# Turned slot order on TensorE, and a TensorE loop body of four rows

## The chip, the cores and the metric

The kernel runs on one core of a Trainium2 chip. The metric is device time in microseconds (us), as the median of several runs; lower is better. The engines are TensorE (PE: matrix products, with its weight loads shown apart as PEld), VectorE (DVE), ScalarE (ACT), GpSimd (POOL) and SyncE (SP), which issues all DMAs. Each engine works through its own list in order and meets the others at semaphores.

## The reference, cut to what matters

The input is 8 images of 256 channels, 64 by 64. A normalisation over the channels is followed by attention in blocks of 8 by 8 queries, each block against a window of 14 by 14 keys, with 8 heads of 32 and relative position logits. Its result is added to x. Then comes a normalisation over each token and a recurrent layer over the 4096 tokens, whose result is added too.

```python
t1 = ln_c(x); q, k, v = wq @ t1, wk @ t1, wv @ t1
attn = softmax(mask(q * SCALE @ k_window.T + rel_height + rel_width))
x = x + w_out @ (attn @ v_window) + b_out
u = ln_t(tokens(x))
for t in range(4096):                       # h = c = 0 before
    i = sigmoid(u[t] @ U_i + b_i + h @ V_i)
    o = sigmoid(u[t] @ U_o + b_o + h @ V_o)
    g = tanh(u[t] @ U_c + b_c + h @ V_c)
    c = h * c + i * g                       # the f gate is not used
    h = o * tanh(c)
out = x + h
```

## The kernel before

There are two stages: attention, up to about 3000 us, and the recurrent layer, from about 3040 us to the end. The change touches only the first.

Attention goes through 64 rows of blocks (8 images, 8 rows of 8 blocks). A row has 8 units (`UNITS`): unit u is two neighbouring blocks with four of the heads. A unit passes through these steps:

- `scores` (PE, L546): 16 quarter-array matmuls into two PSUM banks, which hold one unit;
- `largest` (DVE, L945), then `weigh` on ACT (L813): four exponentials with their sums;
- `invert_sums` (DVE, L951) and `divide_probs` (POOL, L1159);
- `turn_probs` (PE, L556): eight transposes into two banks, copied by `keep_turned` on ACT (L820, first half) and on DVE (L956, second half);
- `weigh_values` (PE, L574): 32 matmuls with the values; `keep_result` (DVE, L961) after each second unit.

Beside the units, each row of the pipeline runs work for its neighbours. For row n+3 it runs the first normalisation: `sum1` (POOL, L1120), `mean1` (PE, L434), `centre1`, `square1`, `var1` (PE, L439), `floor1`, `invert1` (POOL, L1150), `spread1` (PE, L446), `scale1`. For row n+2 it runs the projections `keys`, `values`, `queries` (PE, L485 and L503), two halves each. For row n+1 it runs `relate` (PE, L522 and L526), the position logits, with `place_relative` (DVE, L936) and `place_queries` (ACT, L803). For row n-1 it runs `output` (PE, L485) and `residual` (DVE, L969), and for row n-2 the second normalisation (`sum2` to `scale2`, POOL L1127 to L1155). All six matmuls of the normalisations go through one PSUM bank, and the projections, `relate` and `output` share two, `MISC_A` and `MISC_B`, so the order of these steps is written out by hand in a function `step` of each engine.

On PE a slot u is: `scores(n, u)`, a piece of work, `weigh_values` of unit u-3, a second piece of work, `turn_probs` of unit u-2. The pieces of work are, by slot: `mean1` and `keys 0`; `mean2` and `keys 1`; `values 0` and `values 1`; `queries 0` and `queries 1`; `relate 0` and `var1` with `var2`; `spread1` and `output 0`; `relate 1` alone; `spread2` and `output 1`. `sum1` of row n+4 comes last in POOL's row, and `mean1` of the same data is the first work of PE's next row.

`all_rows` runs four rows straight, then a loop over two rows at a time (28 passes), then four rows straight. All engines use it.

Of the kernel before, what the change touches and what calls it, by code (L numbers as in the profile page):

```python
# [75 lines left out]
def metaformer(nc, x, wq, wk, wv, wo, b_out, rel_y, rel_x, U, V, bias, ident_d, mean_d, onehot_d, mask_d, out):  # L76
    ctx = ExitStack()
    with ctx:
# [350 lines left out]
        def _(pe):  # L429
# [58 lines left out]
            def keys(n, m):  # L488

                if m == 0:  # L490
                    pe.wait_ge(xn_ready, count(n, 1, 1))
                    await_(pe, r_evac, count(n, HEADS, -HEADS))
                else:
                    await_(pe, t_ready, count(n, 2, -6))
                project((MISC_A, MISC_B)[m], w_k, m, lambda kt: xn[:, kt, :]).then_inc(k_ready, 1)

            def values(n, i):

                pe.wait_ge(k_evac, count(n, 2, i + 1))
# [7 lines left out]
            def queries(n, m):  # L507
                pe.wait_ge(v_evac, count(n, 2, m + 1))
                project((MISC_A, MISC_B)[m], w_q, m, lambda kt: xn[:, kt, :]).then_inc(q_ready, 1)

            def relate(n, odd, ahead=True):

                if odd == 0:
                    await_(pe, q_evac, count(n, 2, 3 if ahead else 2), 2 * ROWS)
                else:
                    pe.wait_ge(r_evac, count(n, HEADS, HEADS // 2))
                qv = q_b[n[1] % 2].rearrange("p g (o r c x) -> p g o r c x", o=2, r=BLK, c=BLK)
# [62 lines left out]
            def output(n, m):  # L580

                if m == 0:
                    pe.wait_ge(o_evac, count(n, DUOS, DUOS))
                    await_(pe, q_evac, count(n, 2, 8), 2 * ROWS)
                else:
                    pe.wait_ge(t_ready, count(n, 2, 1))
                project(MISC_B, w_o, m, lambda kt: o_b[n[1] % 2][:, kt, :].rearrange("p (x r c) -> p r x c", x=NB, r=BLK))\
                    .then_inc(y_ready, 1)

            def step(n):  # L590
                before, past, after, ahead, far = row(n, -1), row(n, -2), row(n, 1), row(n, 2), row(n, 3)
                def weigh_late(u):
                    if u >= 3:
                        weigh_values(n, u - 3)
                    elif exists(before):
                        weigh_values(before, u + UNITS - 3)

                def turn_late(u):
# [4 lines left out]

                scores(n, 0)
# [7 lines left out]
                scores(n, 1)  # L612
                if exists(past):
                    mean2(past)
                weigh_late(1)
                if exists(ahead):
                    keys(ahead, 1)
                turn_late(1)

                scores(n, 2)  # L620
                if exists(ahead):
                    values(ahead, 0)
                weigh_late(2)
                if exists(ahead):
                    values(ahead, 1)
                turn_late(2)

                scores(n, 3)
                if exists(ahead):
                    queries(ahead, 0)  # L630
                weigh_late(3)
                if exists(ahead):
                    queries(ahead, 1)
                turn_late(3)

                scores(n, 4)
                if exists(after):
                    relate(after, 0)
                weigh_late(4)
# [4 lines left out]
                turn_late(4)  # L644

                scores(n, 5)
                if exists(far):
                    spread1(far)
                weigh_late(5)
                if exists(before):  # L650
                    output(before, 0)
                turn_late(5)

                scores(n, 6)
                if exists(after):
                    relate(after, 1)
                weigh_late(6)
                turn_late(6)

                scores(n, 7)  # L660
                if exists(past):
                    spread2(past)
                weigh_late(7)
                if exists(before):
                    output(before, 1)
                turn_late(7)
# [25 lines left out]
            all_rows(pe, step)  # L692
            end, past = (0, ROWS - 1), (0, ROWS - 2)
            weigh_values(end, UNITS - 3)
            turn_probs(end, UNITS - 2)
            mean2(past)
            weigh_values(end, UNITS - 2)
            turn_probs(end, UNITS - 1)
            var2(past)
            weigh_values(end, UNITS - 1)  # L700
            spread2(past)
            for m in range(G):
                output(end, m)
# [66 lines left out]
        def _(act):  # L770
            copy = nc.scalar.activation

            def keep_keys(n, m):
                await_(act, k_stored, count(n, 16))
                act.wait_ge(k_ready, count(n, 2, m + 1))
                copy(k_st[:, m, :], ps[:, (MISC_A, MISC_B)[m], :], ACT.Copy, scale=SCALE).then_inc(k_evac, 1)
# [45 lines left out]
            def step(n):  # L822
                before, after, ahead = row(n, -1), row(n, 1), row(n, 2)
                for u in range(UNITS):
                    if u >= 3:
                        keep_turned(n, u - 3)
                    elif exists(before):
                        keep_turned(before, u + UNITS - 3)
# [3 lines left out]
                    if u in (0, 1) and exists(ahead):  # L832
                        keep_keys(ahead, u)
                    if u == 2 and exists(ahead):
                        keep_values(ahead, 0)
                        keep_values(ahead, 1)
                    if u == 3 and exists(ahead):
                        keep_queries(ahead, 0)
                        keep_queries(ahead, 1)
# [507 lines left out]
```

## Time and profile before

| what | value |
|---|---|
| median of 3 runs | 4669.51 us (4665.8 to 4677.31) |
| the profiled execution | 4672.46 us, span 4670.6 us |
| PE busy | 4430.0 us, 95% of the span |
| ACT, DVE, POOL busy | 2697.3, 2371.9, 1810.6 us |
| DMA | 486.09 MB, mean 104 GB/s |
| mean granted clock of PE | 0.981 |

The span is the time from the first instruction to the last. PE's busy time is modelled: a matmul's end is reckoned, so consecutive groups overlap by some hundredths of a microsecond, and the difference between two starts is the surer figure. The granted clock is a share of full speed: 1.00 is 2.4 GHz and 0.50 is 1.2 GHz. An idle time in square brackets stands ahead of the instruction that ended it, with the work that the profile holds for the releaser; where that work had long been done, it was something else.

### The profile page before, as it was taken

What the parts mean: (1) busy time and instruction counts of PE and PEld (TensorE: products, weight loads), DVE (VectorE), ACT (ScalarE), POOL (GpSimd) and SP (SyncE); (2) the same over time, 40 slices, a digit from 0 to 9 for tenths busy, and PEclk for the clock granted to TensorE, in tenths of its full rate; (3) what the DMA queues carried; (4) which work ended last, traced back from release to release, by engine and by line L of the source; (5) the groups of instructions that cost most, each with busy time, mean ns of one, the idle gap of its engine ahead of it and who ended that gap; (6) DMA issues with size and microseconds to landing.
All of it is one profiled execution on the core that took longest, in us unless ns stands there. A gap on an engine that the chain in (4) does not pass through costs nothing. (4 is left out here: it accounts for less than half of the span.)

```text
span 4670.6 us, 138361 instructions
## 1 busy us (share of the span) xinstructions
PE 4430.0 (95%) x52160; PEld 3414.7 (73%) x52160; DVE 2371.9 (51%) x4046; ACT 2697.3 (58%) x7799; POOL 1810.6 (39%) x1173
## 2 busy tenths in 40 slices
PE   5999999999999999999999999799999999999998
PEld 3666666666666666666666666589999999999997
DVE  1556565665656565656566565523333333333333
ACT  3666666666666666666666666444444444444443
POOL 2444454545455444444454544411122222222222
PEclk8999999999999999999999999999999999999999
DMA  4445444545454454544454544520120220220200
GB/s 128 116 127 123 127 125 124 126 126 130 120 130 125 126 126 126 125 124 125 125 128 124 130 119 122 132 114 0 72 94 13 108 108 0 108 108 0 108 36 36
DMA packets 737431, 486.09 MB, mean 104 GB/s; under 512 B 548858, under 2 KB 683002, under 8 KB 733308
## 3 DMA queue, kind: packets, MB, share of 16 engines
q1 hardware_dynamic: 737020, 479.59, 36.7%
q8 instruction: 383, 6.28, 0.6%
q14 instruction: 28, 0.23, 0.0%
HBM read 310.92 MB, written 168.57 MB: 103 GB/s over the span
## 5 line engine op out<-in xcount | busy, mean ns | idle before, releaser
L1159 POOL TENSOR_TENSOR arena<-arena 128x784 f32<-128x784 f32 x512 | 765.3, 1495 | 1351.5 <-DVE arena L951 1350.5
L813 ACT ACTIVATE arena<-ps,arena 128x196 f32<-128x196 f32 x2048 | 840.4, 422 | 446.4 <-DVE arena L945 446.4
L870 ACT ACTIVATE arena<-ps,gate_bias 128x128 f32<-128x128 f32 x1824 | 569.9, 363 | 849.2 <-PE ps L726 849.2
L726 PEld LDWEIGHTS ps<-arena 128*128 128x128 f32 x7296 | 862.3, 192 | 18.1 <-DVE arena L1060 1.8
L726 PE MATMUL ps<-arena 128*128 128x128 f32 x7296 | 863.8, 275 | 1.9 <-DVE arena L1060 1.6
L717 PE MATMUL ps<-arena 128*128 128x256 f32 x3648 | 839.7, 380 | 11.7 <-issue 11.7
L485 PE MATMUL ps<-arena 128*128 128x512 f32 x1536 | 773.9, 627 | 3.7 <-DVE arena L919 2.8
L717 PEld LDWEIGHTS ps<-arena 128*128 128x128 f32 x3648 | 671.4, 191 | 91.1 <-issue 12.0
L556 PEld LDWEIGHTS ps<-arena 128*98 128x98 f32 x4096 | 462.6, 129 | 183.7 <-issue 168.0
L803 ACT ACTIVATE arena<-arena 32x512 f32<-32x512 f32 x512 | 577.7, 1128 | 9.6
L1052 DVE TENSOR_TENSOR arena<-arena 128x256 f32<-128x256 f32 x304 | 129.3, 425 | 837.4 <-ACT arena L870 837.4
L945 DVE TENSOR_REDUCE arena<-ps 128x4 f32<-128x784 f32 x512 | 497.8, 972 | 104.2 <-PE ps L546 101.0
L556 PE MATMUL ps<-arena 128*98 128x128 f32 x4096 | 539.8, 275 | 0.0
L1214 POOL TENSOR_TENSOR arena<-arena 128x1024 f32<-128x1024 f32 x64 | 190.2, 2971 | 874.0 <-DVE arena L1060 874.0
L546 PE MATMUL ps<-arena 64*64 64x196 f32 x8192 | 474.2, 347 | 54.9 <-ACT arena L803 41.8
L956 DVE COPY arena<-ps 98x512 f32<-98x512 f32 x512 | 353.6, 691 | 333.3 <-PE ps L556 321.3
L820 ACT ACTIVATE arena<-ps 98x512 f32<-98x512 f32 x512 | 304.7, 595 | 261.8 <-PE ps L556 261.8
L485 PEld LDWEIGHTS ps<-arena 128*128 128x128 f32 x1536 | 265.7, 192 | 246.2 <-issue 213.9
L574 PEld LDWEIGHTS ps<-arena 98*32 98x32 f32 x16384 | 258.9, 111 | 220.8 <-issue 211.1
L936 DVE TENSOR_TENSOR arena<-ps,arena 32x512 f32<-32x512 f32 x512 | 351.9, 687 | 131.1 <-PE ps L526 119.1
L813 ACT ACTIVATION_READ_ACCUMULATOR arena<-ps,arena 128x1 f32 x2048 | 417.0, 204 | 0.0
L546 PEld LDWEIGHTS ps<-arena 64*64 64x64 f32 x8192 | 271.8, 135 | 167.2 <-issue 152.3
(58 smaller groups left out, 4303.2 us busy)
## 6 DMA issues: line engine op xcount, KB each, us to landing
arena<-v_scratch SPq DMA_DIRECT2D x1024, 98.0 KB
arena<-in_x SPq DMA_DIRECT2D x128, 512.0 KB, 4.3
arena<-k_scratch SPq DMA_DIRECT2D x256, 225.5 KB, 3.8
arena<-tn_scratch SPq DMA_DIRECT2D x9, 4096.0 KB, 21.4
k_scratch<-arena SPq DMA_DIRECT2D x64, 512.0 KB, 3.8
v_scratch<-arena SPq DMA_DIRECT2D x64, 512.0 KB, 4.5
t_scratch<-arena SPq DMA_DIRECT2D x256, 128.0 KB, 4.2
tn_scratch<-arena SPq DMA_DIRECT2D x256, 128.0 KB, 3.3
```

The source lines that it names most:

```text
L485: last = mm(ps[:, bank, :], w[:, kt, m * P:(m + 1) * P], rhs(kt), start=(kt == 0), stop=(kt == G - 1))
L546: last = mm(ps[Q * par:Q * par + Q, S_BANK + hl, 256 * a:256 * a + KEYS], q_a[n[1] % 2][dims, pair, i, Q * hl:Q * hl + Q], keys_of(k_line[ ...
L556: last = nc.tensor.transpose(ps[0:KH, PT_BANK + kh, P * s:P * s + P], probs[u % BUFS][:, s, KH * kh:KH * kh + KH], ident)
L717: mm(dst[:, m], w_u[:, k, kt, P * m:P * m + P], src[:, kt], start=(m == 0 and kt == 0), stop=False, skip_group_check=True)
L726: last = mm(ps[:, 3 * (r // 2 % 2) + k, lo:lo + COLS], w_h[:, k, kt, P * m:P * m + P], prev[:, kt, :], start=False, stop=(m == G - 1 and k ...
L803: copy(dst.rearrange("p (x o) q -> p o x q", o=2), q_b[n[1] % 2][lo:lo + D, g, :].rearrange("p (o q x) -> p o x q", q=Q, o=2), ACT.Copy)\
L813: last = copy(probs[u % BUFS][:, s, :], ps[:, S_BANK + s // 2, 256 * (s % 2):256 * (s % 2) + KEYS], ACT.Exp, bias=nmx[u % BUFS][:, s:s + 1 ...
L870: last = nc.scalar.activation(gate[k][:, COLS * m:COLS * m + COLS], ps[:, 3 * (r // 2 % 2) + k, COLS * (G * (r % 2) + m):COLS * (G * (r % ...
L936: tt(to_all[to:to + D, :, a, odd::2, Q * hl:Q * hl + Q], ps[lo:lo + D, MISC_A, :].rearrange("p (g q x) -> p g x q", g=G, x=NB // 2), far.u ...
L945: nc.vector.tensor_reduce(nmx[u % BUFS], s, AX_X, ALU.max, negate=True).then_inc(mx_ready, 1)
L956: cp(p_t[u % 2][0:KH, 1].rearrange("p l q -> p (l q)"), ps[0:KH, PT_BANK + 1, :]).then_inc(pt1_evac, 1)
L1159: nc.gpsimd.tensor_tensor(probs[u % BUFS], probs[u % BUFS], rc[u % BUFS].unsqueeze(2).to_broadcast([P, HPG, KEYS]), ALU.mult)\
```

## The change

PE's slot becomes `turn_probs` of unit u-2, the work, `scores(n, u)`, `weigh_values` of unit u-2. The work is dealt out anew: `spread2` (now of row n-3) and `relate 0`; `mean1` and `keys 0`; `keys 1` and `values 0`; `mean2` and `values 1`; `relate 1`; `var1`, `var2` and `output 0`; `queries 0` and `queries 1`; `spread1` and `output 1`. Both halves of `keys` use `MISC_B`. ACT, DVE and POOL get their lists in the order that goes with it: on DVE `largest` comes last in a unit, and the inversion of the sums of unit u-1 and the copy of the turned scores of unit u-2 come before it; POOL divides unit u-1 in unit u, adds `sum2` in unit 2 and `sum1` in unit 6. PE's loop takes four rows a pass (14 passes); the other engines keep two. SP's list is as it was. The diff, cut to its core:

```diff
             def keys(n, m):
                 if m == 0:
                     pe.wait_ge(xn_ready, count(n, 1, 1))
-                    await_(pe, r_evac, count(n, HEADS, -HEADS))
+                    await_(pe, t_ready, count(n, 2, -6))
                 else:
-                    await_(pe, t_ready, count(n, 2, -6))
-                project((MISC_A, MISC_B)[m], w_k, m, lambda kt: xn[:, kt, :]).then_inc(k_ready, 1)
+                    pe.wait_ge(k_evac, count(n, 2, 1))
+                project(MISC_B, w_k, m, lambda kt: xn[:, kt, :]).then_inc(k_ready, 1)
...
             def step(n):                                     # PE
-                scores(n, 0)
-                if exists(far):
-                    mean1(far)
-                weigh_late(0)
-                if exists(ahead):
-                    keys(ahead, 0)
-                turn_late(0)
...
+                turn_next(0)
+                if exists(late):
+                    spread2(late)
+                if exists(after):
+                    relate(after, 0)
+                scores(n, 0)
+                weigh_next(0)
+
+                turn_next(1)
+                if exists(far):
+                    mean1(far)
+                if exists(ahead):
+                    keys(ahead, 0)
+                scores(n, 1)
+                weigh_next(1)
...
-            all_rows(pe, step)
+            for n in range(4):
+                step((0, n))
+            with pe.Fori(1, ROWS // 4 - 1) as quarter:
+                for n in range(4):
+                    step((quarter * 2, n))
+            for n in range(4):
+                step((ROWS // 2 - 2, n))
...
             def step(n):                                     # DVE
+                    if u >= 2:
+                        keep_turned(n, u - 2)
+                    if u >= 1:
+                        invert_sums(n, u - 1)
+                    if u == 0 and exists(late):
+                        scale2(late)
...
+                    largest(n, u)
...
             def step(n):                                     # POOL
+                    if u == 2 and exists(past):
+                        sum2(past)
+                    if u == 6 and exists(next_far):
+                        sum1(next_far)
+                    if u >= 1:
+                        divide_probs(n, u - 1)
-                if exists(row(n, 4)):
-                    sum1(row(n, 4))
```

## Rows read from the trace of the kernel before

**Rows 1.** Stage table: stretch; us, busy (x count) of PE, PEld, DVE, ACT, POOL; PEclk; DMA
```profile
1500.00:2000.00 500.00, 477.38 (x7022) 322.48 (x7021) 299.71 (x475) 331.84 (x958) 246.70 (x174) 0.98 0.50 126
```

**Rows 2.** Waits of PE, 1000 to 2000 us: waiter, releaser: us, times, longest
```profile
PE ps L546 <- ACT arena L803: 17.5, 11, 1.8
PE ps L434 <- POOL arena L1120: 14.9, 12, 1.3
PE ps L446 <- POOL arena L1155: 10.3, 16, 0.7
```

**Rows 3.** Timeline of PE, start and us: `scores(n, 0)`, 56 rows apart
```profile
268.95 0.89 PE L546 MATMUL ps<-arena 64*64 64x196 f32 x16
...
2845.00 0.89 PE L546 MATMUL ps<-arena 64*64 64x196 f32 x16
```

**Rows 4.** Timeline of PE: the starts of two neighbouring rows
```profile
1512.56 1.12 PE L434 MATMUL ps<-arena 128*128 128x512 f32 x2 [1.34 <-POOL arena L1120]
...
1553.63 1.98 PE L485 MATMUL ps<-arena 128*128 128x512 f32 x4
1555.45 1.04 PE L556 MATMUL ps<-arena 128*98 128x128 f32 x8
1558.04 0.90 PE L546 MATMUL ps<-arena 64*64 64x196 f32 x16 [1.55 <-ACT arena L803]
```

**Rows 5.** Timeline of all engines before the second of these row starts
```profile
1552.12 0.69 DVE L956 COPY arena<-ps 98x512 f32<-98x512 f32 x1
...
1553.05 0.65 PE L574 MATMUL ps<-arena 98*32 98x64 f32 x32
...
1553.72 1.41 DVE L936 TENSOR_TENSOR arena<-ps,arena 32x512 f32<-32x512 f32 x2
```

**Rows 6.** DMA queues, 1554 to 1556 us: packets, MB, share
```profile
q8 instruction: 1, 0.02, 3.7%
```

**Rows 7.** Timeline of PE: relate to var; a slow row; the next row's spread1
```profile
1535.31 1.15 PE L522 MATMUL ps<-arena 128*64 128x64 f32 x32
...
1537.32 0.65 PE L574 MATMUL ps<-arena 98*32 98x64 f32 x32
1537.90 1.95 PE L439 MATMUL ps<-arena 128*128 128x1 f32 x16
...
1541.06 1.59 PE L546 MATMUL ps<-arena 64*64 64x196 f32 x16
1542.57 1.11 PE L446 MATMUL ps<-arena 128*128 128x128 f32 x4
...
1588.67 0.62 PE L446 MATMUL ps<-arena 128*128 128x128 f32 x4 [0.74 <-POOL arena L1155]
```

**Rows 8.** Stage table of single stretches of 3 us
```profile
1540.00:1543.00 3.00, 3.00 (x26) 1.93 (x24) 2.25 (x6) 1.72 (x2) 2.10 (x3) 0.54 0.35 98
...
3007.00:3010.00 3.00, 0.18 (x2) 0.18 (x2) 0.36 (x1) 0.00 (x0) 2.63 (x2) 1.00 0.37 79
3010.00:3013.00 3.00, 1.46 (x40) 1.28 (x40) 0.49 (x2) 0.00 (x0) 0.83 (x1) 0.73 0.89 376
```

**Rows 9.** Timeline of PE, prologue (projection halves) and last row (scores, weigh)
```profile
77.51 3.60 PE L485 MATMUL ps<-arena 128*128 128x512 f32 x8
80.95 1.02 PE L434 MATMUL ps<-arena 128*128 128x512 f32 x2
...
2983.88 0.90 PE L546 MATMUL ps<-arena 64*64 64x196 f32 x16 [0.93 <-ACT arena L813]
2984.70 0.65 PE L574 MATMUL ps<-arena 98*32 98x64 f32 x32
```

**Rows 10.** Timeline of all engines: one unit from scores to division
```profile
1522.24 0.89 PE L546 MATMUL ps<-arena 64*64 64x196 f32 x16
...
1526.11 0.18 DVE L951 RECIPROCAL arena<-arena 128x4 f32<-128x4 f32 x1 [1.93 <-ACT arena L813]
...
1526.37 1.49 POOL L1159 TENSOR_TENSOR arena<-arena 128x784 f32<-128x784 f32 x1 [3.75 <-DVE arena L951]
```

More of the change, by code:

```diff
@@ L590, in step, with turn_next @@
             def step(n):
[L591 to L598, printed above, removed]
+                before, past, late = row(n, -1), row(n, -2), row(n, -3)
+                after, ahead, far = row(n, 1), row(n, 2), row(n, 3)
+                def turn_next(u):
                     if u >= 2:
@@ L643, in step @@
                     var2(past)
-                turn_late(4)
+                if exists(before):
+                    output(before, 0)
                 scores(n, 5)
+                weigh_next(5)
+                turn_next(6)
+                if exists(ahead):
+                    queries(ahead, 0)
+                    queries(ahead, 1)
+                scores(n, 6)
+                weigh_next(6)
+                turn_next(7)
                 if exists(far):
                     spread1(far)
[L649 to L663, printed above, removed]
                 if exists(before):
                     output(before, 1)
-                turn_late(7)
+                scores(n, 7)
+                weigh_next(7)
             def normalise(n):
@@ L691, in _ @@
             pe.wait_ge(q_evac, 4)
-            all_rows(pe, step)
-            end, past = (0, ROWS - 1), (0, ROWS - 2)
-            weigh_values(end, UNITS - 3)
+            for n in range(4):
[5 more added lines that the diff above has]
+                step((ROWS // 2 - 2, n))
+            end, past, late = (0, ROWS - 1), (0, ROWS - 2), (0, ROWS - 3)
             turn_probs(end, UNITS - 2)
-            mean2(past)
+            spread2(late)
             weigh_values(end, UNITS - 2)
             turn_probs(end, UNITS - 1)
+            mean2(past)
+            weigh_values(end, UNITS - 1)
+            output(end, 0)
             var2(past)
-            weigh_values(end, UNITS - 1)
+            output(end, 1)
             spread2(past)
-            for m in range(G):
-                output(end, m)
             mean2(end)
@@ L775, in keep_keys @@
                 act.wait_ge(k_ready, count(n, 2, m + 1))
-                copy(k_st[:, m, :], ps[:, (MISC_A, MISC_B)[m], :], ACT.Copy, scale=SCALE).then_inc(k_evac, 1)
+                copy(k_st[:, m, :], ps[:, MISC_B, :], ACT.Copy, scale=SCALE).then_inc(k_evac, 1)
             def keep_values(n, i):
@@ L855, in _ @@
             end = (0, ROWS - 1)
-            for u in range(3):
-                keep_turned(end, UNITS - 3 + u)
+            for u in range(2):
+                keep_turned(end, UNITS - 2 + u)
             act.wait_ge(tn_stored, 64 * ROWS)
@@ L1001, in step @@
                             floor2(past)
-                    if u in (4, 6):
-                        keep_result(n, (u - 4) // 2)
                         if exists(after):
-                            place_relative(after, (u - 4) // 2, range(1, 2))
-                    if u == 5 and exists(far):
+                            place_relative(after, 1, range(2, HPG))
+                    if u == 7 and exists(far):
                         scale1(far)
-                    if u == 7 and exists(past):
-                        scale2(past)
+                    largest(n, u)
             def normalise(n):
@@ L1023, in _ @@
             all_rows(dve, step)
[L1024 to L1025 removed]
+            end, past, late = (0, ROWS - 1), (0, ROWS - 2), (0, ROWS - 3)
             residual(past, 1)
@@ L1028, in _ @@
             keep_turned(end, UNITS - 2)
+            invert_sums(end, UNITS - 1)
+            scale2(late)
+            keep_turned(end, UNITS - 1)
             centre2(past)
-            keep_turned(end, UNITS - 1)
             keep_result(end, 3)
+            residual(end, 0)
             floor2(past)
+            residual(end, 1)
             scale2(past)
-            for m in range(G):
-                residual(end, m)
             centre2(end)
```

128 lines of the change are left out of this document (72 added, 56 removed).

## The prediction

> **What bounds the kernel now.** I read the stage table first. Between 1500 and 2000 us TensorE (PE) is busy 477.38 of 500 us at a granted clock of 0.98 [rows 1]; no other engine is above two thirds. So attention is paced by PE's program order, and an edit pays where it removes a hole in that order, a slow stretch of the clock, or a dear change from one kind of matmul to the next. The second view is the list of PE's waits. It has three entries for 1000 us [rows 2]. To turn them into a price for one row of blocks, take the start of `scores(n, 0)` at 268.95 and 56 rows later at 2845.00: (2845.00 - 268.95) / 56 = 46.0 us a row [rows 3]. 1000 us are 21.7 rows, so the waits cost 17.5 / 21.7 = 0.81, 14.9 / 21.7 = 0.69 and 10.3 / 21.7 = 0.47 us a row.
>
> Third, the timeline says what each is. The 1.34 us hole is `mean1`, the second step of a row, waiting for `sum1` (L1120), which POOL runs last in the row before [rows 4]. The 1.55 us hole before `scores(n, 0)` [rows 4] comes in every second row only. It is put down to ACT L803, but what it needs had ended: the last two `place_relative`, which give the score weights their last rows, at 1553.72 + 1.41 = 1555.13, while PE was still turning until 1555.45 + 1.04 = 1556.49 [rows 4, 5]. One row in two is the loop's period, and an instruction block was fetched between 1554 and 1556 [rows 6]: I read this hole as the jump back of PE's loop. In those rows it also covers the wait for `sum1`. The third hole, 0.74 us, is `spread1` waiting for POOL's power (L1155), one slot after the `var` step [rows 7].
>
> **What the change removes.** PE's slot u was scores(u), work, weigh(u-3), work, turn(u-2); it becomes turn(u-2), work, scores(u), weigh(u-2). `sum1` moves to POOL's unit 6 and `mean1` to slot 1, over two slots later: the 0.69 us goes, with nothing late behind it. `spread1` goes from one slot behind `var1` to two (slot 7 after slot 5): the 0.47 goes. `weigh` behind `spread2` now starts 0.24 us after a DVE copy that ended at 1552.12 + 0.69 = 1552.81 [rows 5], so it waits too, some 0.2 us a row. In the new order every weigh has a work step and the scores between it and its turn: 0.2 goes. Together -1.36 us a row.
>
> **The jump back.** 27 jumps become 13. The holes do not halve with them, since the hole is what is left of the fetch after PE's queued work runs out. The sequencer could pass the weigh of the old last slot only when DVE's copy let it, about 1553.05 [rows 5], and PE restarted at 1558.04 [rows 4]: fetch and restart take up to 5.0 us, of which 3.4 were covered by weigh, output half and turn. In the new order weigh is last before the jump. It is let go by ACT's copy of the turned scores, about 1.6 us before the row ends (slot 7 of the walk below, 4.7 - 3.1), and it lasts 0.6. So the new hole lies between 1.6 (nothing changes) and 5.0 - 0.6 = 4.4 us; with 1.6 us of cover it is 3.4, and I take 3.6. 13 x 3.6 = 47 us against 17.5 / 21.7 x 60 = 48: about 0 for the whole kernel; ends -27 and +9.
>
> The Trainium skill ("Runtime: NRT & Kernel Launch", Instruction fetch mechanics) says that a taken branch whose target is outside the pages held must fetch it by DMA before execution goes on, and that PE holds 2048 instructions. The block of [rows 6] agrees with it. "TensorE: Matmul & The Clock Gate" (its table of specifications) gives PE a queue of 64; weigh is 32 loads and 32 matmuls, so by that rule the jump is met only as weigh begins, the hole is 4.4 us (an estimate), and the sum below comes out 10 us higher.
>
> **Junctions.** The matmuls themselves are the same. Two pairs of projection halves now stand back to back (keys 1 and values 0, queries 0 and 1). Eight such matmuls in a row took 80.95 - 77.51 = 3.44 us, 1.72 a half [rows 9]; ahead of a turn a half takes 1555.45 - 1553.63 = 1.82 [rows 4]: -0.1 each. Weigh straight behind scores costs nothing new: there scores took 2984.70 - 2983.88 = 0.82 from start to start [rows 9], their own 0.89 less an overlap of 0.07, which stands between weigh and `var` too (1537.90 - 1537.32 = 0.58, with 0.65 of its own [rows 7]). Turn to work and work to scores do not occur at full speed in the trace. There are 16 such junctions a row; the nearest (half to half, half to turn) differ by 0.10. Bounds -1.0 and +0.8 us a row; I take -0.3, nearest to the back-to-back row, as most sides use the whole array.
>
> **The clock.** In some rows the granted clock fell to half behind the `var` step (0.54 over 1540 to 1543 [rows 8]); there scores took 1.59 against 0.90 us and the spread 1.11 against 0.62 [rows 4, 7], 1.2 us, and with the turn before them, an estimate, some 1.5 us a drop. In the new order `var` has a turn before and an output half behind it, where weigh and half-array `relate` stood before it: I take half of these drops away. But a hole of 3 us was followed by the lower level before: PE ran 0.18 of 3 us from 3007, and from 3010 the clock was 0.73 [rows 8]. I expect a drop after each jump, 13 x 1.5 = 20 us. A mean clock of 0.98 [rows 1] is 2% of the 2760 us of 60 rows, 55 us, of which half goes, so -27 + 20 is about 0 for two figures as rough as these; ends -55 and +80.
>
> **New waits.** The new order ties turn(u) closer to its chain: scores start at 1522.24, DVE's reciprocal at 1526.11, POOL's division ends at 1526.37 + 1.49 = 1527.86 [rows 10], plus the 0.24 that PE took behind DVE [rows 5]: 5.85 us from scores to turn. PE gives it scores 0.82, weigh 0.58 and the whole next slot. A slot is turn 1.04 - 0.07 = 0.97 [rows 4], its work, scores and weigh. With 2.01 for `relate` (1537.32 - 1535.31), 1.8 for `var` [rows 7], 1.82 for a projection half or 1.72 back to back, 1.0 for a mean and 0.55 for a spread (1.12 and 0.62 of their own [rows 4, 7]), slots 0 to 7 come to 4.9, 5.2, 5.9, 5.2, 4.4, 6.0, 5.9 and 4.7 us: only slot 4, that of `relate(1)` (4.4 + 1.4 = 5.8), is short, by 0.05; the others have 0.25 to 1.55 to spare. The exponentials free the score banks just before the reciprocal, 3.87 us after scores begin, under the shortest slot. ACT's copy of turned scores waits for them, from 3.87 - 1.40 = 2.47 us into the next slot, and if it takes DVE's 0.69 [rows 5] ends 3.1 to 3.2 in; weigh comes 4.4 - 0.6 = 3.8 us in at the earliest. DVE's moved steps (`place_relative`, `centre`, `scale`) end before the slot's scores, in slots 1 and 4 by no more than 0.1. POOL's squares end before the next division. On SP, `store_norm` comes with the later `scale2` at the same point of a row as before, ahead of the loads of x, keys and values, which are wanted a third of a row later. I add 0.1 us a row; ends 0 and +0.5. If a cover fails, turn waits at the head of its slot, with the whole of PE behind it.
>
> The tail: `weigh` and `output` of the last row no longer queue behind `var2`; -3 us. The recurrent stage is untouched.
>
> **The sum.** -0.69 - 0.47 - 0.2 - 0.3 + 0.1 = -1.56 us a row, times 60 = -94; jump 0, clock 0, tail -3: -97. On the profiled execution, 4670.6 - 97 = 4574 us in the span. Its own time, 4672.46, is 3 us over the median of the runs, 4669.51; for the median this gives **4572 us**, 2.1% less.
>
> **Rivals.** (a) The jump back stays as well covered as now (1.6 us a hole) and leaves the clock alone: 27 + 20 us better, 4525. For it: the old loop covers most of its fetch. Against it: weigh at the end has only 0.6 us of work. (b) The clock drops in every row behind `var` as well as after each jump: 60 x 1.5 = 90 us in place of 27, 4635; if the jump's drops are twice as long, 4655. The Trainium skill ("TensorE: Matmul & The Clock Gate", Part 1) states that idling lowers the clock; [rows 8] agrees. (c) Slower than before: the chain to turn is longer in the new order by 1 us (DVE or POOL not free when its turn comes, since reciprocal and division now stand behind the copy of the turned scores). Then slots 0, 1, 3, 4 and 7 make turn wait 0.55, 0.25, 0.25, 1.05 and 0.75 us: 2.85 a row in place of the 0.1, net +1.2, 60 x 1.2 = +72: 4742. It decides from about 0.75 us on, where the waits eat up the 1.56. For it: five slots have no more than 0.75 us of margin. Against it: in the walk no engine is late by over 0.1. (d) The change does not do what it says, and the waits on `sum1` and the power come back elsewhere: +1.16 x 60 = +70, 4642. Against it: both have over a slot of slack.
>
> **How the numbers follow.** Forecast 0.55 (own range 4535 to 4610), (a) 0.15, (b) 0.12, (c) 0.12, (d) 0.06. A change of 0.3% is 14 us, about what a measurement of this kernel can tell from none. The first three and most of (d) are faster by more: 0.84; same 0.05, from small versions of (c) and the end of (b); slower 0.11. The range from (a)'s 4510 to 4655 leaves out (c) and the ends of the others.
>
> **What would show it.** Right: no PE wait on L1120 or L1155; some 13 holes before `turn_probs` of a row, 3 to 4.4 us long, each with a block of instructions, and the lower clock behind them; a row of about 44.4 us. Wrong: PE waiting on L1159 at the head of slots (c); holes of 1.6 us (a); a clock below 0.98 over the rows (b).

## The result and the profile after

The changed kernel takes 4491.51 us in the median (4489.79 to 4492.07), against 4670.8 us for the kernel before in the same comparison: a ratio of 0.9615, 95% interval 0.9598 to 0.9631. That is 179 us less where 97 were forecast, and outside the range, on the fast side. The profiled execution of after took 4489.79 us.

The head of the page of after, and the stage table of the stretch of [rows 1] (same columns):

```profile
span 4488.0 us, 138471 instructions
PE 4325.6 (96%) x52160; PEld 3407.4 (76%) x52160; DVE 2378.2 (53%) x4046; ACT 2673.1 (60%) x7799; POOL 1809.2 (40%) x1173
```

```profile
1500.00:2000.00 500.00, 488.13 (x7469) 342.08 (x7470) 323.41 (x510) 349.05 (x1024) 260.28 (x184) 0.99 0.53 134
```

The number of PE's matmuls that fit into these 500 us rose from 7022 to 7469, by 6.4%, while its busy time rose by 10.75 us, 2.3%. So only a part of the gain is idle time removed: the same matmuls also follow each other faster. The list of PE's waits, 1000 to 2000 us, has two entries where [rows 2] had three (waiter, releaser: us, times, longest):

```profile
PE ps L565 <- issue: 21.8, 6, 4.3
PE ps L535 <- issue: 0.2, 1, 0.2
```

No wait on another engine is left. L565 is `turn_probs`, the first work of a row, and "issue" means that PE itself had nothing to run: this is the jump back, 21.8 / 6 = 3.6 us each. `scores` (L555 now) of two rows, 56 rows apart, as in [rows 3]:

```profile
261.40 0.90 PE L555 MATMUL ps<-arena 64*64 64x196 f32 x16
...
2670.07 0.89 PE L555 MATMUL ps<-arena 64*64 64x196 f32 x16
```

(2670.07 - 261.40) / 56 = 43.01 us a row in place of 46.00, 2.99 less; the forecast was 1.56 less. Over the 56 rows that is 167 us, the rest of the span's 182.6 lies in the first rows (row 4 starts 7.55 us earlier) and in the last ones (7.67 us). Now the row itself. First PE's timeline of before in the row of [rows 4] (start, us, engine, line; x is the number of matmuls), then the same kinds of work in after:

```profile
1513.62 0.65 PE L574 MATMUL ps<-arena 98*32 98x64 f32 x32
...
1516.02 1.04 PE L556 MATMUL ps<-arena 128*98 128x128 f32 x8
1516.99 0.89 PE L546 MATMUL ps<-arena 64*64 64x196 f32 x16
...
1523.07 1.99 PE L503 MATMUL ps<-arena 128*128 128x256 f32 x8
1524.99 0.65 PE L574 MATMUL ps<-arena 98*32 98x64 f32 x32
```

```profile
1511.66 1.02 PE L434 MATMUL ps<-arena 128*128 128x512 f32 x2
1512.52 1.88 PE L485 MATMUL ps<-arena 128*128 128x512 f32 x4
1514.33 0.89 PE L555 MATMUL ps<-arena 64*64 64x196 f32 x16
...
1515.74 1.08 PE L565 MATMUL ps<-arena 128*98 128x128 f32 x8
1516.65 1.88 PE L485 MATMUL ps<-arena 128*128 128x512 f32 x4
1518.37 1.89 PE L506 MATMUL ps<-arena 128*128 128x256 f32 x8
1520.19 0.89 PE L555 MATMUL ps<-arena 64*64 64x196 f32 x16
```

Read from start to start. A mean (L434) took 1513.62 - 1512.56 = 1.06 us with `weigh` behind it [rows 4], and takes 0.86 with a projection half behind it. The first half of the values (L503) took 1.92 with `weigh` behind it; a half takes 1.72 with another half behind it and 1.81 or 1.82 with `scores` behind it. A turn took 0.97 ahead of `scores` and takes 0.91 ahead of whole-array work. Summed over a row with the medians of the rows, before and after: eight turns 7.78 and 7.43, two means 2.11 and 1.72, eight projection halves 14.77 and 14.41, two spreads 1.13 and 0.97, `var` 1.81 and 1.71: 1.36 us of junctions. `scores` (0.82) and `weigh` (0.58) take what they took.

A row of after without a jump takes 41.53 us, the same to 0.01 us in most rows. The quickest rows of before, without a jump and at full clock, take 43.94; less 0.74 for the wait of `spread1` and 0.23 for that of `weigh` behind `spread2`, they have 1.44 more, which agrees with the 1.36. With 1.40 for the junctions the two means split as follows: before 46.00 = 41.53 + 1.40 dearer junctions + 2.21 holes (`mean1` 0.71, `spread1` 0.48, `weigh` behind `spread2` 0.23, the jump 0.79) + 0.86 lower clock; after 43.01 = 41.53 + 0.85 jump + 0.63 lower clock. The clock's share is what is left over, with short stops in it. The 0.23 are the 0.79 from `spread2` to `weigh` less the 0.56 from `spread1` to `weigh`, where nothing waits.

A jump in after, on PE's timeline and in the stage table of the same place:

```profile
1457.41 0.65 PE L583 MATMUL ps<-arena 98*32 98x64 f32 x32
1461.27 1.94 PE L565 MATMUL ps<-arena 128*98 128x128 f32 x8 [3.21 <-issue]
```

```profile
1458.00:1461.00 3.00, 0.06 (x5) 0.00 (x0) 1.51 (x3) 1.73 (x8) 0.00 (x0) 0.90 0.37 111
1461.00:1464.00 3.00, 2.73 (x13) 2.36 (x14) 0.75 (x2) 1.59 (x2) 0.00 (x0) 0.50 0.50 142
```

`weigh` runs, PE is empty for 3.21 us, and then the granted clock is 0.50, the 1.2 GHz level: the turn takes 1.94 us of busy time in place of 1.08.

### The profile page after: what moved, and what is told of

Read it like the earlier page. It is cut to its first block, busy times and chain, and to the rows that moved or that the text cites. A ratio compares the mean times of both kernels' runs of the same rounds, so it can differ in the third digit from the quotient of the medians.

```text
span 4488.0 us, 138471 instructions
## 1 busy us (share of the span) xinstructions
PE 4325.6 (96%) x52160; PEld 3407.4 (76%) x52160; DVE 2378.2 (53%) x4046; ACT 2673.1 (60%) x7799; POOL 1809.2 (40%) x1173
## 4 chain that ended last, share of the span: by engine, by line
PE 95%; issue 2%; POOL 1%; DVE 1%; ACT 1%; POOLq 0%; ACTq 0%; DVEq 0%
PE ps L742 18%; PE ps L733 18%; PE ps L485 15%; PE ps L565 12%; PE ps L555 9%; PE ps L583 6%; PE ps L506 5%; PE ps L531 3%; PE ps L535 3%; PE ps L434 2%; PE ps L439 2%; PE ps L446 1%; ACT arena L829 0%; POOL arena L1187 0%; DVE arena L965 0%
## 5 line engine op out<-in xcount | busy, mean ns | idle before, releaser
L485 PE MATMUL ps<-arena 128*128 128x512 f32 x1536 | 730.3, 605 | 6.7 <-DVE arena L939 2.8
L565 PE MATMUL ps<-arena 128*98 128x128 f32 x4096 | 565.4, 282 | 52.4 <-issue 47.6
L565 PEld LDWEIGHTS ps<-arena 128*98 128x98 f32 x4096 | 434.0, 129 | 102.1 <-issue 49.6
L555 PEld LDWEIGHTS ps<-arena 64*64 64x64 f32 x8192 | 264.9, 132 | 272.6 <-issue 250.4
L555 PE MATMUL ps<-arena 64*64 64x196 f32 x8192 | 459.4, 339 | 12.9 <-ACT arena L829 12.7
L583 PE MATMUL ps<-arena 98*32 98x64 f32 x16384 | 335.4, 222 | 1.3 <-ACT arena L836 1.3
```

The costliest lines, as they stand in the source:

```text
L485: last = mm(ps[:, bank, :], w[:, kt, m * P:(m + 1) * P], rhs(kt), start=(kt == 0), stop=(kt == G - 1))
L555: last = mm(ps[Q * par:Q * par + Q, S_BANK + hl, 256 * a:256 * a + KEYS], q_a[n[1] % 2][dims, pair, i, Q * hl:Q * hl + Q], keys_of(k_line[ ...
L565: last = nc.tensor.transpose(ps[0:KH, PT_BANK + kh, P * s:P * s + P], probs[u % BUFS][:, s, KH * kh:KH * kh + KH], ident)
L583: last = mm(ps[D * j:D * j + D, O_BANK, lo:lo + Q], v_t[n[1] % 2][0:KH, 2 * duo + par, kh, D * h:D * h + D], p_t[u % 2][0:KH, kh, slot, Q ...
```

## Experiments

### The two halves of the change, and no loop at all

Four kernels separate the order of the slots from the loop of PE: the new order with the old loop of two rows, the old order with a loop of four rows, and both orders with PE's 64 rows written straight, without a loop.

New order, loop of two rows:

```diff
-            for n in range(4):
-                step((0, n))
-            with pe.Fori(1, ROWS // 4 - 1) as quarter:
...
+            all_rows(pe, step)
```

> The changed kernel with PE's loop put back to two rows a pass: 27 jumps back instead of 13, all else as changed. Theory: with weigh last before the jump each jump costs a hole of about 3.7 us and a clock drop of about 2 us behind it, 5.8 us in all (a jump row of the changed kernel takes about 47.3 us against 41.53 for a straight one). So 14 jumps more give +81 us: 4572 us. Rival, a jump is worth the 1.6 us hole of the kernel before and no drop: +22 us, 4514 us.

Old order, loop of four rows:

```diff
-            all_rows(pe, step)
+            for n in range(4):
+                step((0, n))
+            with pe.Fori(1, ROWS // 4 - 1) as quarter:
+                for n in range(4):
+                    step((quarter * 2, n))
+            for n in range(4):
+                step((ROWS // 2 - 2, n))
```

> The kernel before with only PE's loop changed to four rows a pass. Theory: half of the jumps go, but in each of those rows mean1 then waits 1.34 us for sum1 where the jump's 1.6 us hole had covered that, so 14 x 0.2 to 0.3 = 3 to 4 us are gained and the verdict is the same time: 4665 us. Rival, the longer body is the main source of the gain: a jump is worth as much as in the changed kernel, 14 x 5.8 = 81 us: 4590 us.

New order, no loop (old order, no loop: the same lines in the kernel before):

```diff
+            for n in range(ROWS):
+                step((0, n))
```

> The changed kernel with no loop on PE at all: the 64 rows stand one behind the other, no jump back. Theory: 13 x 5.8 us go, 4416 us, with all rows at 41.5 us and hardly a clock drop left. Rival, the fetch of straight code falls behind or the jumps cost only the old 1.6 us: 4470 us or more.

> The kernel before with no loop on PE: 64 rows one behind the other, the old slot order. Theory: the jumps' holes go, but mean1 then waits for sum1 in every row, rows of 45.35 us plus the clock drops behind var: 27 x 0.3 to 0.6 = 8 to 16 us gained, 4655 to 4664 us; against the changed kernel without a loop the new order alone is then worth some 250 us, more than 4 us a row. Rival, a good part of the change's gain is the loop: 4600 us or less.

Measured, median us and ratio to the kernel before with its 95% interval:

| PE's loop | old order | new order |
|---|---|---|
| two rows, 27 jumps | 4670.5 (before) | 4604.74, 0.986 [0.9836, 0.9885] |
| four rows, 13 jumps | 4695.15, 1.0052 [1.0029, 1.0075] | 4491.51, 0.9615 [0.9598, 0.9631] |
| no loop | 4657.04, 0.9977 [0.9961, 0.9992] | 4406.96, 0.9437 [0.9414, 0.946] |

Read down the columns. In the old order the 27 jumps cost 14 us in all, and half as many in a longer loop cost 38, where the forecast (4665) and its rival had both expected a gain. In the new order 27 jumps cost 198 us, 7.3 each, and 13 cost 85, 6.5 each. Read across: without any loop the order alone is worth 4657 - 4407 = 250 us; with the loop of two rows 66 of them are left, and the loop of four rows wins 113 back, together the 179 of the change. By itself the order is worth 66 us, and the longer loop costs 25.

Why the jumps cost nothing in the old order is in the list of waits, 1000 to 2000 us, of the old order without a loop:

```profile
PE ps L434 <- POOL arena L1121: 32.4, 22, 1.5
PE ps L446 <- POOL arena L1156: 10.5, 15, 0.7
```

Against 14.9 us in 12 waits [rows 2] `mean1` now waits for `sum1` in each row, 22 times, and the sum of 32.4 equals the 17.5 and 14.9 of [rows 2] together: the jump hid a wait that was as long. In the new order that wait is gone and the jump stands bare. In the new order with the loop of two rows the list begins with

```profile
PE ps L565 <- issue: 47.4, 11, 4.7
...
```

and 47.4 / 11 = 4.3 us a hole. The forecast of 4572 for this kernel and its rival of 4514 both missed. The forecast took 5.8 us, hole and lower clock together, for each of 14 more jumps; measured are 113 / 14 = 8.1. The hole is 4.37 us in the mean of the 27 jumps, not 3.7, and short stops inside `relate` add 12.4 us in all; the rest was not separated.

### The junctions

Two trials put `weigh` of the old order behind the turn, so that it no longer follows the work; one in slots 0 to 6, one in slots 1 to 5 only:

```diff
-                weigh_late(0)
                 if exists(ahead):
                     keys(ahead, 0)
                 turn_late(0)
+                weigh_late(0)
...
```

> The kernel before with one part alone: in slots 0 to 6 weigh_late stands behind turn_late, so that it meets the next scores (both in quarters of the array) and the two pieces of work meet each other (both on the whole array). Slot 7, the loops and all other engines stay. Theory, the gain beyond the forecast is the dear change between whole-array and part-array matmuls: about 1.1 us a row from junctions and up to 0.4 us from a shorter wait of spread1, which now has weigh ahead of it: 60 x 1.5 = 90 us, 4580 us, with mean 0.86 us instead of 1.06 and the first projection half 1.72 instead of 1.92 from start to start. Rival, junctions are worth the 0.3 us of the forecast or less, and the rest came from the jumps and the clock: at most 40 us, 4630 us.

> The kernel before with weigh_late behind turn_late in slots 1 to 5 alone; slots 0, 6 and 7 keep the old order, so that keep_result in DVE's unit 0, centre1 behind it and the weigh behind spread2 are not made late. Theory (junctions between whole-array and part-array work are dear): the junction savings stay, 0.2 each for the two pairs of projection halves, 0.2 for mean2, 0.1 for keys 1, 0.2 for spread1 and output 0, 0.9 us a row, and the new waits of the first attempt go: 60 x 0.9 = 54 us, 4615 us. Rival, the reordering costs as much in waits wherever it is done: 4670 us or more.

Measured: 4711.11 us, ratio 1.0086 [1.0063, 1.0108], and 4671.17 us, 0.9995 [0.9982, 1.0007]. The forecasts of 4580 and 4615 failed; for the second trial the rival (4670 or more, as much is lost in waits) came true. The junctions did get cheaper, as PE's timeline of the first shows:

```profile
1499.77 3.72 PE L503 MATMUL ps<-arena 128*128 128x256 f32 x16
1503.33 1.04 PE L556 MATMUL ps<-arena 128*98 128x128 f32 x8
```

The pair of values takes 1503.33 - 1499.77 = 3.56 us with nothing between, where the two took 1.92 + 1.83 = 3.75 before. But the list of waits, 1000 to 2000 us, now has

```profile
PE ps L434 <- issue: 20.9, 21, 1.0
PE ps L574 <- DVE arena L956: 15.2, 22, 0.8
```

`mean2` waits 1.0 us in each row, since DVE's `centre1` queues behind a `keep_result` that waits for the later `weigh`, and `weigh` itself waits for the copy of the turned scores. PE's waits in these 1000 us add up to 84.7 us in the first trial and 64.5 in the second, against 42.7 in [rows 2]. So in the old order the cheaper junctions are paid back in waits, and these trials don't give the price of the junctions. A kernel without waits can, and the new order without a loop has none worth the name (0.7 us in 1000). There the works of slots 1, 2, 5 and 6 were parted, the first left ahead of `scores` and the second put behind it, so that `weigh` follows a work again in four of eight slots:

```diff
-                    values(ahead, 0)
                 scores(n, 2)
+                if exists(ahead):
+                    values(ahead, 0)
                 weigh_next(2)
...
```

(as well `mean1` behind `scores(n, 1)`, `output 0` behind `scores(n, 5)` and `queries 1` behind `scores(n, 6)`; ACT copies values 0 and queries 1 behind its exponentials.)

> The changed kernel without a loop on PE (4407 us, rows of 41.53 us without a wait), with the work of slots 1, 2, 5 and 6 split around scores, so that four scores are no longer next to weigh and eight steps change between whole-array and part-array work once more (two of ACT's copies move behind the exponentials to go with it; nothing is added or left out). Theory (each such change costs 0.1 to 0.2 us): mean1 0.2, keys 1 and values 0 0.2, var and output 0 0.2, queries 0.2 more, 0.8 us a row without a wait on PE: rows of 42.3 us, 60 x 0.8 = 48 us, 4455 us. Rival, the order of the pieces costs nothing by itself and the gain is in the waits: 4407 us.

Measured: 4452.95 us, ratio 0.9532 [0.9516, 0.9548], 46 us more than the 4406.96 of the same kernel unparted, and no wait but one of 0.5 us in 1000. PE's timeline, two places:

```profile
1535.42 1.12 PE L434 MATMUL ps<-arena 128*128 128x512 f32 x2
1536.48 0.65 PE L583 MATMUL ps<-arena 98*32 98x64 f32 x32
...
1540.62 1.99 PE L506 MATMUL ps<-arena 128*128 128x256 f32 x8
1542.54 0.65 PE L583 MATMUL ps<-arena 98*32 98x64 f32 x32
```

A half takes 1.92 us and a mean 1.06 as soon as `weigh` stands behind them, as in the kernel before. The row is 42.21 us where it was 41.53, with the same matmuls. So it is the neighbour that sets the price: eight changes of neighbour a row make 0.69 us in the mean, with as few stretches of lower clock (three in the 56 rows of either kernel) and without waits. The forecast (4455) was right. The run prices these eight; that the whole 1.36 us are junctions rests on the times from start to start above.

### The clock behind var

In the new order without a loop, `var1` and `var2` were put behind `relate`; in the order before, they had `relate` and one `weigh` ahead of them:

```diff
                 if exists(after):
                     relate(after, 1)
+                if exists(far):
+                    var1(far)
+                if exists(past):
+                    var2(past)
                 scores(n, 4)
```

> The changed kernel without a loop on PE (4407 us, 3 clock drops in 56 rows), with var1 and var2 moved from ahead of output 0 in slot 5 to behind relate 1 in slot 4, as in the kernel before, where half-array relate work stood ahead of them. Theory (a drop comes where var follows a stretch of little whole-array work): drops come back in about half of the rows, 30 x 1.5 = 45 us, 4452 us. Rival, the drops of the kernel before came from the holes in PE's work and not from the place of var: 4407 us.

Measured: 4453.95 us, ratio 0.9534 [0.9517, 0.955]; 47 us for one move of two steps. Not all of it is the clock: rows without a drop take 41.75 us in place of 41.53, 0.22 more, which is 13 us in 60 rows. Its timeline behind `var`, and the stage table there:

```profile
1507.98 1.95 PE L439 MATMUL ps<-arena 128*128 128x1 f32 x16
1509.86 0.90 PE L555 MATMUL ps<-arena 64*64 64x196 f32 x16
...
1511.27 1.95 PE L565 MATMUL ps<-arena 128*98 128x128 f32 x8
1513.01 2.72 PE L485 MATMUL ps<-arena 128*128 128x512 f32 x4
```

```profile
1508.00:1511.00 3.00, 3.00 (x56) 2.67 (x58) 0.86 (x2) 0.86 (x1) 1.17 (x1) 1.00 0.44 149
1511.00:1514.00 3.00, 3.00 (x35) 2.34 (x24) 2.20 (x4) 2.04 (x9) 0.00 (x0) 0.55 0.14 33
```

The granted clock falls to 0.55 in the stretch behind, without an idle moment of PE ahead of it (busy 3.00 of 3.00), and turn and half take 1.95 and 2.72 us of busy time in place of 1.08 and 1.88. It does so in 24 of 56 rows, in the same place of the row. Before, 22 of 56 rows had it; after has two, and the new order without a loop three. What stands around `var` thus decides: with the half-array `relate` ahead of it and `scores` behind it the lower clock follows in two rows of five, with a turn ahead and an output half behind almost never.

Neither neighbour does it alone, as other runs show. The kernel with the parted works has a turn ahead of `var` and `scores` behind it (start to start 1.78 us):

```profile
1511.27 1.84 PE L439 MATMUL ps<-arena 128*128 128x1 f32 x16
1513.05 0.89 PE L555 MATMUL ps<-arena 64*64 64x196 f32 x16
```

The lower clock follows in three of its 56 rows. The two trials with `weigh` behind the turn have `relate` straight ahead of `var` and a turn behind it, and show it there in four and two rows. Which stretch of work around `var` makes the clock fall stays open: the kernel before also had a turn behind `var`, with `relate` and `weigh` ahead, and fell in 22.

### The jump and what stands behind it

The old order with a loop of four rows had a longer hole than with two: 2.79 us in the mean against 1.63. In the trace of the old order with four rows two instruction blocks are fetched between 1563.5 and 1568 us, ahead of a restart at 1569.90, not one as in [rows 6] (packets, MB, share of the DMA engines' time):

```profile
q8 instruction: 2, 0.03, 5.0%
```

The same kernel with 128 further instructions (increments of a semaphore that nobody waits for) ahead of the rows, so that the loop lies elsewhere in the program:

```diff
+            for _ in range(128):
+                pe.sem_inc(passed, 1)
```

> The kernel before with PE's loop of four rows (which was slower than the kernel before), and 128 single semaphore increments on PE ahead of the rows, which move the loop by half a block of instructions. Theory: the longer hole of the four-row loop (3 us against 1.6) comes from a second block, the one past the loop's end, that is fetched just before the block at its start; moved by half a block the two no longer meet, the hole is 1.6 us again, and the time that of the kernel before plus some 5 us of increments: 4670 us. Rival, a longer body always costs a longer hole: 4695 to 4700 us.

Measured: 4686.89 us, ratio 1.0024 [1.0015, 1.0034]; row 4 starts at 286.2 us and not at 267.7, so the increments cost 18.5 us ahead of the loop (the forecast of 4670 allowed some 5), and the rest is 4668 us. The hole fell to 1.81 us in the mean, and in the same stretch, ahead of a restart at 1569.28, there is one block:

```profile
q8 instruction: 1, 0.02, 1.3%
```

So the place of the loop in the program is worth a microsecond of hole a jump there, and 4695 - 4668 = 27 us in all, two a jump: the lower clock follows 11 of the 13 jumps in the first kernel and 4 of 13 in the second. In the first, the two blocks start within 1.1 us of each other at 11 jumps (holes of 2.5 us and more); at the other two they lie 1.4 and 2.0 us apart, and the holes are 1.65 and 1.40.

In the new order the jump was given more work ahead of it: in the last row of a pass, `output 1` moves from ahead of `scores` to behind `weigh`, the last work before the jump (1.8 us):

```diff
-                if exists(before):
+                if exists(before) and n[1] < 3:
                     output(before, 1)
                 scores(n, 7)
                 weigh_next(7)
+                if exists(before) and n[1] >= 3:
+                    output(before, 1)
```

> The changed kernel, with output 1 of the last row of a loop pass behind scores and weigh instead of ahead of them, so that PE still has a projection half in its queue when the jump back is met. Theory (the hole is the fetch less the queued work): the hole shrinks by 1.7 us, from 3.7 to about 2.0, and less of the clock drop is seen: 13 x 1.8 = 23 us and up to 10 more, less 13 x 0.2 for the dearer junctions: 4465 us. Rival, the hole is set by where the loop lies in the blocks of instructions and not by the queued work: 4494 us.

Measured: 4494.32 us, ratio 0.9613 [0.9594, 0.9631]: no gain, where 4465 were forecast. PE's timeline at one jump:

```profile
1452.75 0.89 PE L555 MATMUL ps<-arena 64*64 64x196 f32 x16 [1.06 <-ACT arena L831]
...
1458.27 1.08 PE L565 MATMUL ps<-arena 128*98 128x128 f32 x8 [2.12 <-issue]
...
1461.70 0.92 PE L531 MATMUL ps<-arena 128*64 128x64 f32 x25 [1.54 <-issue]
```

The hole did shrink to 2.12 us (2.0 in the mean of 13). But PE stops again inside `relate`, here ahead of its eighth matmul, and does so behind each jump: 13 times, 0.5 to 2.9 us, 24.7 us in all (in after such stops add up to 3 us). And the last `scores` of the pass waits 1.06 us for exponentials, since PE comes to it 1.8 us earlier. The 13 x 1.7 = 22 us won at the hole are lost in these two, 22 us more of stops and 14.8 us of waits; less time at the lower clock (37.5 us in the 56 rows, 71.7 in after) makes up for the rest. An instruction block is fetched between 1459 and 1460.5, behind the restart and ahead of the second stop:

```profile
q8 instruction: 1, 0.02, 3.9%
```

The second stop ends 2.39 us after that block starts, and at each of the 13 jumps it ends 2.2 to 2.7 us after a block starts. So it reads as a wait for the block, and then the place of the loop must move it. The loop was entered one row later, so that all of it lies one row of PE's program further on (644 matmuls and as many weight loads, not the 130 instructions that the expectations name), once with this cover and once in the kernel after:

```diff
-            for n in range(4):
+            for n in range(5):
                 step((0, n))
             with pe.Fori(1, ROWS // 4 - 1) as quarter:
-                for n in range(4):
+                for n in range(1, 5):
                     step((quarter * 2, n))
-            for n in range(4):
+            for n in range(1, 4):
                 step((ROWS // 2 - 2, n))
```

> The kernel after with output 1 of the last row of TensorE's loop body put behind scores and weigh, as in the run that gave 4494 us, but the loop is entered one row later (five rows straight, 14 passes of four, three rows behind), so that all of the loop lies some 130 instructions further on in TensorE's program. In the earlier run the hole behind each jump fell from 3.7 to 2.0 us, but relate 0, the first work behind it, stood 1.5 to 2.9 us more at the same matmul, the nineteenth behind the jump, for the next block of instructions. Theory (that second stall belongs to where the restart lies in its block of instructions): the hole stays at 2.0 us, the stall inside relate 0 goes, 13 x 1.9 us, some 25 us, are gained: 4468 us. Rival (after a jump the instructions come no sooner wherever the loop lies, so that what the cover gives ahead is taken behind): 4494 us.

> The kernel after, only with the loop entered one row later (five rows straight, 14 passes of four, three rows behind), so that TensorE's loop lies some 130 instructions further on. Theory (the hole behind a jump is set by the jump; the place of the loop moves only the short stalls of 0.3 to 0.7 us inside relate 0 that a few passes show): 4484 to 4491 us, hole 3.7 us. Rival (the place of the loop sets how long each jump takes, as in the old order, where a shift of 128 instructions took the hole from 2.8 to 1.8 us): 4467 us or lower with a hole of 2.7 us, or 4515 and more with one of 4.7 us.

Measured: 4464.49 us, ratio 0.9551 [0.9536, 0.9567], with the cover, and 4485.84 us, 0.9602 [0.9586, 0.9618], without it. The waits of the first, 1000 to 2000 us, and one of its jumps:

```profile
PE ps L565 <- issue: 10.2, 5, 2.7
PE ps L555 <- ACT arena L831: 5.3, 5, 1.1
...
```

```profile
1665.39 1.08 PE L565 MATMUL ps<-arena 128*98 128x128 f32 x8 [1.45 <-issue]
1666.30 0.60 PE L446 MATMUL ps<-arena 128*128 128x128 f32 x4
1666.83 1.15 PE L531 MATMUL ps<-arena 128*64 128x64 f32 x32
1667.82 1.10 PE L535 MATMUL ps<-arena 128*64 128x64 f32 x32
```

The hole stays at 1.9 us in the mean, `relate` runs through, no stop over 0.2 us is left inside it at any jump, and 30 us are won against the same cover in the old place, as forecast (4468). Without the cover the place alone leaves the hole at 3.5 us and is worth 6 us, within the spread of the two measurements. So in the new order the cover alone and the place alone gave nothing that can be told from none, and both together 27 us. That the cover alone moves the stop to the next block is the reading that fits the traces.

The fastest of all is the new order without a loop on PE, 4406.96 us, which beats both kernels; of those with a loop it is the last one with the cover, 4464.49.

## Why the prediction was wrong, by its own steps

**The step that failed: "Junctions", -0.3 us a row.** It measured -1.36 from start to start and -1.44 as a remainder, -1.4 in round figures, outside even its own bound of -1.0. Of the 1.43 us a row by which the sum missed, this is 1.1, over 60 rows 66 of the 82 us. The direction was right and the bound came from the wrong place: it was reckoned from the 0.10 by which two junctions of projection halves differ, for sixteen new junctions, and what the old ones cost was not asked. The trace of before had it. `weigh` behind a half made it 1.92 where [rows 9] have 1.72 for the same half, and behind a mean 1.06. Both stand in the timeline, and the change takes `weigh` away from behind all such work.

The rows show a pattern: work on parts of the array costs something when it is entered from whole-array work (`weigh` behind a half 0.20, `scores` or a turn, which uses 98 of the 128 columns, behind a half 0.10), and nothing more when it is left (`weigh` takes 0.58 before a turn, before a half and before `scores`). Whether the change of tile size or the weight loads that go with it sets the price was not tried. The Trainium skill ("TensorEngine Tiling (Array Packing)", Key Properties) says that changing the tiling mode, and not just the tile, drains TensorE. The rows agree where whole-array work ends, and show no such cost from `scores` (64 by 64) to `weigh` (98 by 32), 0.82 us as from `scores` to a half.

**The clock, 0 taken, some -0.2 us a row measured** (0.86 to 0.63, both remainders). "Half of these drops" behind `var` was too few: they fell from 22 to 2 in 56 rows. The other half held: one drop behind each of the 13 jumps. The run with `var` behind `relate` shows that the place of `var` brings the drops back.

**The waits, -1.36 taken, -1.42 measured.** No PE wait on `sum1` or on POOL's power is left, and the `weigh` behind `spread2` gave 0.23 where 0.2 was taken.

**The jump back, 0 taken, +0.06 us a row measured.** 13 holes, 3.2 to 4.3 us, mean 3.66 against the 3.6 taken, and 0.85 us a row in place of 0.79. The working held in its kind. ACT's copy that lets the last `weigh` go, at the jump shown above, is

```profile
1455.73 0.61 ACT L836 ACTIVATE arena<-ps 98x512 f32<-98x512 f32 x1
```

It ends at 1456.34, and PE restarts at 1461.27, 4.93 us later, of which 1.73 were covered by the work still queued (forecast 5.0 and 1.6). In the mean of the 13 jumps it is 5.39 us, above the forecast's upper bound, so part of the closeness of 3.6 to 3.66 is luck. The estimate by the Trainium skill ("TensorE: Matmul & The Clock Gate", its table of specifications), 4.4 us, lies above all 13 holes; with 27 jumps the mean was 4.37. In the new order a jump costs 6.5 us in all, as the kernel without a loop shows, the hole and the lower clock behind it; the forecast had booked that clock under its own term.

**New waits, +0.1 taken, 0 measured.** Slot 4, the one without margin, in the timeline of all engines:

```profile
1525.20 0.89 PE L555 MATMUL ps<-arena 64*64 64x196 f32 x16
...
1529.07 0.18 DVE L971 RECIPROCAL arena<-arena 128x4 f32<-128x4 f32 x1 [0.65 <-ACT arena L829]
...
1529.33 1.50 POOL L1187 TENSOR_TENSOR arena<-arena 128x784 f32<-128x784 f32 x1 [0.23 <-DVE arena L971]
...
1531.04 1.08 PE L565 MATMUL ps<-arena 128*98 128x128 f32 x8
```

From `scores` to the turn 1531.04 - 1525.20 = 5.84 us, forecast 5.85; POOL ends at 1530.83 and the turn begins 0.21 us later, without an idle time ahead of it. The cover holds with nothing to spare.

**The tail, -3 taken**: not measured by itself. The start is 7.55 us shorter and the end, from row 60 on, 7.67; these 15.2 us hold eight rows besides the tail, of which the sum counted four.

**The rivals.** (a) fell in its mechanism, since the hole is 3.66 us and not 1.6, though the time came out below even its 4525. (b) fell: the clock got better behind `var`. (c) fell: from row 4 to row 60 no turn waits for a division; in the first and the last rows 13 do, 4.8 us together. (d) fell for the kernel as a whole; the loop of four rows alone, in the old order, did indeed make it slower.

## What to carry to other kernels

Before reordering, list for each kind of step its time from start to start by what follows it; where one step has two times, the dear neighbour is a cost that an order can remove, and it did not show as a wait here. A jump back of a loop cost next to nothing while a wait of the same length stood in the same place, and its whole price appeared when that wait was removed, so loop length and order are to be tried together. When work is put ahead of a jump to cover its fetch, look for the next stop behind it, which may take the gain until the loop is moved in the program.

## What was not expected of the hardware

- The place of a loop in the program moves its jumps: 2.79 us a hole with two instruction blocks fetched ahead of the restart, 1.81 with one, for the same rows shifted by 128 instructions; 13 second stops of 1.9 us in the mean, gone after the loop was moved by one row of PE's program. The Trainium skill ("Runtime: NRT & Kernel Launch", Instruction fetch mechanics) says that instructions come in blocks, fetched in sequence, and that a branch to a block not held must wait for its fetch; the blocks in the trace agree with that, and the runs add that a further block behind the restart can be late too (the second stops end 2.2 to 2.7 us after a block starts).
- The granted clock fell to 1.2 GHz without any idle time of PE, behind `relate` and the sixteen matmuls of one column of `var` (busy 3.00 of 3.00 us), in 24 of 56 rows; with a turn ahead and an output half behind it did so in two of 56, and in three without the loop.
- The same matmuls of a projection half took 1.72, 1.82 or 1.92 us from start to start by what came behind them, which the busy time of 1.88 to 1.99 shows only in part.
